# Two-layer gated transformer on eight cores: w1 rounded by multiply and add, its signs on ScalarE, sums over w2 on VectorE

### What does this kernel compute?

```python
x = x + tanh(g_xattn[0]) * L0_xattn(layernorm(x), ctx_512, ...)   # 16 heads of 16, output times w_out.T
x = x + tanh(g_ffn[0])   * L0_ffn(layernorm(x), w1, b1, w2, b2)
x = x + tanh(g_xattn[1]) * L1_xattn(layernorm(x), ctx_512, ...)   # latent attention, 16 heads of 128
x = x + tanh(g_ffn[1])   * L1_ffn(layernorm(x), ...)              # 64 experts, top 8, and a shared one

def L0_ffn(x, w1, b1, w2, b2):
    h = gelu(bitlinear(x, w1, b1))
    return bitlinear(h, w2, b2)

def bitlinear(x, w, b):
    return act_quant(x) @ weight_quant(w).T + b

def act_quant(x):
    scale = 127.0 / clip(max(abs(x), axis=-1), 1e-5)
    return clip(round(x * scale), -128, 127) / scale

def weight_quant(w):                              # w1 is 1024 x 256, w2 is 256 x 1024
    scale = 1.0 / clip(mean(abs(w)), 1e-5)
    return clip(round(w * scale), -1, 1) / scale  # -1, 0 or 1
```

### What does the change do?

GpSimd rounds w1 in two halves of 1024 columns, each by one multiply-and-add in place, instead of three instructions over 2048 columns; ScalarE takes the signs, which clip to -1, 0 and 1. The sums of absolute values of w2 move from ScalarE to VectorE, around the second normalisation of the attention's output; TensorE's sum of them over partitions moves ahead of the folds of "norm". The folds are spread over other points, banks and copying engines (the entry after a point in FOLDED is the number of folds done by then), four fillers are added after the first scores, and the fillers of "y" go from five to one.

```diff
-FOLDED = {"set 1": 1, "set 2": 2, "set 3": 3, "set 4": 4, "norm": 8, "h1": 11, "turned": 12, "y": 16}
+FOLDED = {"set 1": 1, "set 2": 2, "set 3": 4, "set 4": 5, "norm": 9, "h1": 12, "turned": 13, "y": 16}
...
-FOLD_BANK = (7, 7, 7, 3, 7, 4, 5, 3, 7, 6, 3, 1, 7, 6, 3, 1)
-FOLD_BY_DVE = (7, 8, 9, 13, 15)
-
-WARM = {"start": 24, "attn": 3, "norm": 1, "gelu": 4, "y": 5, "router": 10}
+FOLD_BANK = (7, 7, 7, 3, 4, 7, 5, 3, 4, 7, 6, 3, 1, 7, 6, 3)
+FOLD_BY_DVE = (7, 8, 9, 10, 13, 15)
+
+WARM = {"start": 24, "scores": 4, "attn": 3, "norm": 1, "gelu": 4, "y": 1, "router": 10}
...
             nc.gpsimd.memset(unround[:], -ROUND).then_inc(unround_ready, 1)
             g.wait_ge(w_scale_ready, 1)
-            w1_cols = w_raw[:, 0]
-            own(nc.gpsimd.tensor_scalar(w1_cols, w1_cols, w_scale[:, 0:1], -1.0, ALU.mult, ALU.max))
-            own(nc.gpsimd.tensor_scalar(w1_cols, w1_cols, 1.0, ROUND, ALU.min, ALU.add))
-            nc.gpsimd.tensor_scalar(ternary[:, 0:KD * HID], w1_cols, -ROUND, None, ALU.add).then_inc(wq_ready, 1)
+            for n in range(KD):
+                cols = w_raw[:, 0, n * HID:(n + 1) * HID]
+                nc.gpsimd.tensor_scalar(cols, cols, w_scale[:, 0:1], ROUND, ALU.mult, ALU.add).then_inc(w_rounded, 1)
...
-            absolutes(2)
-            absolutes(3)
+
+            def signs(n, rounded, lo, hi):
+                act.wait_ge(w_rounded, rounded)
+                return nc.scalar.activation(ternary[:, n * KD * HID + lo:n * KD * HID + hi], w_raw[:, n, lo:hi], ACT.Sign,
+                                            bias=unround[:])
+
+            act.wait_ge(unround_ready, 1)
+            signs(0, 1, 0, HID)
+            signs(0, 2, HID, KD * HID).then_inc(wq_ready, 1)
+            warm(ACT.Sqrt)
             copy_folds("set 4")
-            warm(ACT.Sqrt)
...
-            act.wait_ge(unround_ready, 1)
-            act.wait_ge(w_rounded, 1)
-            nc.scalar.activation(ternary[:, KD * HID:], w_raw[:, 1], ACT.Sign, bias=unround[:]).then_inc(wq_ready, 1)
+            signs(1, KD + 1, 0, KD * HID).then_inc(wq_ready, 1)
...
             scores(0)
+            keep_clock(WARM["scores"], bank[7])
             scores(1)
             def weight_sum(n):
                 pe.wait_ge(ones_ready, 2)
-                pe.wait_ge(w_abs_done, 2 * n + 2)
+                pe.wait_ge((w_abs_act, w_abs_dve)[n], 2)
...
             last.then_inc(wout_done, 1)
+            weight_sum(1)
             folds("norm")
             pe.wait_ge(oT_sb, 2)
-            weight_sum(1)
             keep_clock(WARM["norm"], bank[0])
...
+            def w2_absolutes(n):
+                dve.wait_ge(w2_in, 16)
+                nc.vector.tensor_reduce(w_abs[:, 2 + n:3 + n], w_raw[:, 1, n * HID:(n + 1) * HID], AX.X, ALU.add,
+                                        apply_absolute_value=True).then_inc(w_abs_dve, 1)
+
...
                 evacuate_pT(s)
+            w2_absolutes(0)
             normalise_sets(1)
+            w2_absolutes(1)
             dve.wait_ge(wout_done, 1)
```

More of the change, by code:

```diff
@@ L408, in flamingo_core @@
         oT_sb, wout_done, x1_done = (sem(n) for n in ("oT_sb", "wout_done", "x1_done"))
-        w_abs_done, w_sum_ready, w_scale_ready, w_rounded, unround_ready, wq_ready, x_biased_ready = (
-            sem(n) for n in ("w_abs_done", "w_sum_ready", "w_scale_ready", "w_rounded", "unround_ready", "wq_ready",
+        w_abs_act, w_abs_dve, w_sum_ready, w_scale_ready, w_rounded, unround_ready, wq_ready, x_biased_ready = (
+            sem(n) for n in ("w_abs_act", "w_abs_dve", "w_sum_ready", "w_scale_ready", "w_rounded", "unround_ready", "wq_ready",
                              "x_biased_ready"))
@@ L632, in absolutes @@
             def absolutes(n):
-                act.wait_ge((w1_in, w2_in)[n // 2], 16)
+                act.wait_ge(w1_in, 16)
                 spare = qk[:, HP // 2:].rearrange("p h c -> p (h c)")[:, 0:HID]
                 if n > 0:
[L637 to L640, removed]
+                    act.wait_ge(w_abs_act, n)
+                nc.scalar.activation(spare, w_raw[:, 0, n * HID:(n + 1) * HID], ACT.Abs, accum_out=w_abs[:, n:n + 1]
+                                     ).then_inc(w_abs_act, 1)
             for s in range(SETS + 1):
@@ L805, in folds @@
                     pe.wait_ge(fold_in[p], 16)
-                    if FOLD_BANK[n] == 3:
+                    if FOLD_BANK[n] in (2, 3):
                         pe.wait_ge(negmax_ready, QH)
```

### Where does the old version spend its time?

One profiled execution on the slowest core, in us unless ns is written; L12 is line 12 of the kernel. 1 busy time (PEld: TensorE's weight loads), 2 busy tenths in 40 slices (PEclk: granted clock), 3 DMA queues, 4 the chain that ended last, 5 costly groups with the idle time before them and its releaser, 6 DMA issues.

```text
span 154.9 us, 2656 instructions; the slowest of 8 cores (153.5 to 154.9 us)
## 1 busy us (share of the span) xinstructions
PE 134.3 (87%) x908; PEld 100.4 (65%) x912; DVE 91.2 (59%) x227; ACT 81.5 (53%) x183; POOL 51.5 (33%) x60
## 2 busy tenths in 40 slices
PE   6977999950139997799999999999799999999993
PEld 2335579630017665677888788794577888888881
DVE  0847654699509442357566467444564787878721
ACT  3418984970008383054553623477747776766430
POOL 4370005999999000226524654039100000000000
PEclk9997899998555999999999999999999999999999
DMA  4899999999999999999620541000000000000000
GB/s 83 203 326 325 305 324 329 325 326 306 340 332 342 335 321 311 342 349 335 222 110 0 203 144 63 2 0 4 0 0 0 2 4 0 0 0 0 0 0 34
DMA packets 6476, 25.74 MB, mean 166 GB/s; under 512 B 1088, under 2 KB 1600, under 8 KB 6208
## 3 DMA queue, kind: packets, MB, share of 16 engines
q1 hardware_dynamic: 6048, 25.35, 50.3%
q10 hardware_dynamic: 416, 0.23, 0.9%
HBM read 25.45 MB, written 0.13 MB: 165 GB/s over the span
## 4 chain that ended last, share of the span: by engine, by line
PE 76%; POOL 13%; DVE 5%; ACT 3%; issue 2%; POOLq 0%; DVEq 0%
PE pair_bank L1124 15%; PE pair_bank L1149 9%; PE pair_bank L999 8%; PE pair_bank L825 6%; PE pair_bank L1060 5%; POOL w_raw L512 5%; POOL w_raw L513 5%; PE pair_bank L987 4%; PE pair_bank L1020 4%; POOL ternary L514 3%; PE pair_bank L780 3%; PE pair_bank L1034 3%; PE pair_bank L1078 3%; PE pair_bank L1044 2%; PE pair_bank L1138 2%; PE pair_bank L789 2%
## 5 line engine op out<-in xcount | busy, mean ns | idle before, releaser
L549 POOL TENSOR_TENSOR own_cos<-own_cos,partner_sin 128x384 f32<-128x384 f32 x7 | 7.0, 996 | 29.2 <-DVE partner_sin L1329 29.2
L825 PE MATMUL pair_bank<-filler 128*128 128x512 bf16 x43 | 12.9, 452 | 1.7 <-POOL filler L472 1.3
L999 PE MATMUL pair_bank<-q_heads,query_raw 128*96 128x128 f32 (+2 forms) x80 | 13.0, 291 | 1.4 <-DVE partner_sin L1329 0.9
L999 PEld LDWEIGHTS pair_bank<-q_heads,query_raw 128*96 128x96 f32 (+2 forms) x80 | 9.0, 146 | 5.5 <-issue 2.2
L1395 DVE TENSOR_TENSOR act_u<-silu,pair_bank 128x256 f32<-128x256 f32 x16 | 6.7, 421 | 9.4 <-ACT silu L751 9.4
L512 POOL TENSOR_SCALAR w_raw<-w_raw,w_scale 128x2048 f32<-128x2048 f32 x1 | 7.2, 7170 | 14.2 <-DVE w_scale L1247 14.2
L386 POOL TENSOR_TENSOR own_low<-own_quads,w_high 128x256 fp32r<-128x256 f32 x12 | 8.4, 725 | 8.6 <-ACT w_high L723 8.6
L568 ACT ACT_TABLE_LOAD x8 | 10.3, 1283 | 1.9 <-issue 1.7
L825 PEld LDWEIGHTS pair_bank<-filler 128*128 128x128 bf16 x47 | 5.2, 116 | 8.6 <-issue 4.3
L683 ACT ACTIVATE probs_all<-pair_bank,lneg 128x256 f32<-128x256 f32 x16 | 6.7, 471 | 7.2 <-DVE lneg L1337 7.2
L1324 DVE TENSOR_TENSOR own_cos<-pair_bank,c_sb 128x384 f32<-128x384 f32 x8 | 4.5, 558 | 10.1 <-PE pair_bank L999 10.1
(11 more groups left out here) (227 smaller groups left out, 347.3 us busy)
## 6 DMA issues: line engine op xcount, KB each, us to landing
fold_raw<-fold_w SPq DMA_DIRECT2D x8, 576.0 KB, 17.7
fold_raw<-experts SPq DMA_DIRECT2D x6, 768.0 KB, 17.4
query_raw<-query_w SPq DMA_DIRECT2D x8, 448.0 KB, 20.2
own_quads<-experts SPq DMA_DIRECT2D x4, 768.0 KB, 19.9
query_raw<-experts SPq DMA_DIRECT2D x4, 768.0 KB, 5.4
w_raw<-w SPq DMA_DIRECT2D x2, 1024.0 KB, 10.7
w_raw<-experts SPq DMA_DIRECT2D x2, 768.0 KB, 10.5
par<-params SPq DMA_DIRECT2D x1, 640.0 KB, 24.2
```

The costliest lines, as they stand in the source:

```text
L549: nc.gpsimd.tensor_tensor(own_cos[p % 2][:], own_cos[p % 2][:], partner_sin[p % 2][:], ALU.add).then_inc(roped, 1)
L825: nc.tensor.matmul(free_bank, filler[:, 0:P], filler[:], start=True, stop=True)
L999: last = nc.tensor.matmul(bank[2][lo:hi, f * P:(f + 1) * P], w[:, at:at + hi - lo], q[:, j], start=True, stop=True)
```

### What were the times without the change?

| | us |
|---|---|
| median of 3 runs | 156.56 (156.35 to 156.71) |
| the profiled execution's own time | 156.97 |
| its span on the slowest core (all cores 153.5 to 154.9) | 154.9 |
| first matmul of the feed-forward layer (L937) | 45.01 |
| first matmul of the latent attention (L987) | 59.11 |
| first matmul of the experts (L1124) | 111.53 |

### What was expected?

The prediction took GpSimd's rounding of w1 as the wait before the feed-forward layer; gains of 10, 1.2 and about 1 us, less 0.8 us, gave 156.6 - 11.4 = 145.2 us, range 143.0 to 148.7.

### Did it help?

Run time went down by 8.3%.

| | before | after |
|---|---|---|
| median, us | 156.57 (156.35 to 156.71, 4 runs) | 143.5 (143.34 to 143.64, 4 runs) |
| ratio | | 0.9166, 95% interval 0.915 to 0.9182 |
| the profiled execution's own time | 156.97 | 143.34 |
| its span, slowest core (all cores) | 154.9 (153.5 to 154.9) | 141.2 (140.6 to 141.2) |
| granted clock, mean over the span, by core | 0.934 to 0.955 | 1.000 on all |

A forecast was written before the change was run, and what follows sets the result against it.

The forecast's parts named there:

- The main cause: Before the w1 matmuls: three GpSimd instructions (7.18, 7.09, 5.39 us) replaced by about 2 us on GpSimd, 2 us of signs.
- GpSimd blocks VectorE: Rounding of 256 activation columns, 6.18 us on VectorE behind GpSimd's second instruction, was put at 0.4 us once unblocked.
- The first matmul over w1: Start of the feed-forward layer: estimated at 35 us instead of 45.01, 10 us gained, then limited by the activations' chain.
- 0.6 us late: Activations' chain before the w1 matmuls: ends about 0.6 us later than possible, from two w2 sums and one more fold.
- From there to the latent attention: From w1 matmuls to first latent matmul: 1.2 us from clock and folds, about 1 us from fewer folds and fillers.
- 1.0 forecast: Before the latent attention: one fold and four fillers fewer give about 1 us.
- 1.2 forecast: Around the w1 matmuls: TensorE at full clock instead of 0.5, with folds moved ahead, gives 1.2 us more.
- The 0.8 us for tighter queues of TensorE: A loss of 0.8 us set against the gains, for tighter TensorE queues.
- The sums over w2: Two sums moved to VectorE, counted as added work that, with one more fold, ends the activations' chain 0.6 us late.
- The strongest way to the other side: Earlier latent stage meets expert weights still in transfer, ScalarE stalls, gain lost: 157.2 us; chance of slower by over 0.2%: 0.03.

### Why was the prediction right, and what it left out?

The prediction said 145.2 us in a range of 143.0 to 148.7; the kernel took 143.5 us, down from 156.57, a gain of 13.1 us where 11.4 were forecast.

**The main cause was named rightly: the form of the GpSimd instructions that rounded w1.** Three instructions of 7.17, 7.09 and 5.38 us over 128x2048 stood in a row between the scale of w1 and the first matmul of the feed-forward layer; the changed kernel needs 2.21 us. With the three kept, but each written as a multiply and an add (which leaves out the clip), they took 1.97, 1.90 and 1.90 us, and the whole kernel 144.87 us, with nothing else changed: 11.6 us less. With the old three put back into the changed kernel it took 155.0 us. So neither contention nor the number of passes made them slow. The step that carried this, to price the new instruction by the row of the same form over w2 (1.97 us) and not by its slower neighbours, was right.

The Trainium skill bears on it with "GPSIMD Engine Reference", section "Engine selection", which calls operations with one input "roughly line-rate" on GpSimd. The trace agrees for multiply and add (1.97 us for 2048 columns, 0.96 ns a column) and disagrees for multiply and maximum (7.17 us, 3.5 ns a column).

**GpSimd blocks VectorE: right, and now tested.** The prediction read this from one row, the rounding of the activations, which took 6.18 us and ended 0.15 us behind a GpSimd instruction. With that instruction cut into eight pieces the row took 0.35 us, at the same place in its chain. Rows of other lengths end alike: whichever GpSimd instruction was under way, VectorE's row ended 0.14 to 0.15 us behind it. One of them is the normalisation of the same 256 columns in the kernel before, 1.42 us long, while GpSimd's first instruction ended at 32.23:

```profile
30.95 1.42 DVE L1265 TENSOR_SCALAR xn<-x_sb,mv 128x256 f32<-128x256 f32 x1
```

With the old rounding put back into the changed kernel that row took 0.67 us, and 0.35 in the changed kernel, where GpSimd was done. A reduction with one input ran undisturbed beside GpSimd (0.42 us). In the changed kernel the rounding of the activations took 0.35 us. Alone this was worth nothing here: in the run with the pieces the matmuls over w1 still waited for GpSimd, and the time rose to 159.13 us.

The Trainium skill says the same in "SBUF — State Buffer", section "SBUF: two separate sides": the port pair that the two engines share is an exclusive lock, held for the whole instruction. The traces agree: the rows held by GpSimd ended 0.14 to 0.15 us behind its instruction, however long they had been held.

**The first matmul over w1: forecast at 35 us, measured at 33.93.** The prediction had the chain of the activations end 0.6 us late, for two sums over w2 on VectorE and one fold more ahead of it. A delay came, of 0.76 us: the residual after the first attention started 5.65 us after the scale of w1 (24.01 to 29.66), against 4.89 us before (24.79 to 29.68). But it was the fold's: with the old folds and fillers put back, and the sums still on VectorE, the residual came 4.9 us after the scale on seven of eight cores (5.61 on the other), and with the changed folds 5.65 us on all.

The scale itself came 0.8 us sooner, and the prediction had no term for that. On these two cores 0.5 of it stood already at the first transposes (9.23 against 8.73 us, a start that differs by 0.7 us and more among the cores of one run). The other 0.3 lies between these and the scale, a stretch that took 15.3 to 16.4 us by core before (15.9 in the mean) and 15.3 on every core after. This is the work of the four fillers after the first scores, which were left out of the sum: a mis-sized step. Without them the kernel took 144.26 us, 0.8 us more, and on its slowest core TensorE's granted clock was 0.50 from 13 to 16 us, where it is 1.00 with them. They matter more than their mean, because the metric is the slowest core: the dip came on six of eight cores, and without them the spans of the profiled execution were 0.45 us longer in the mean but 1.0 us longer at their longest (142.2 against 141.2).

What is left of the 1.1 us lies behind the residual. The normalisation in that chain fell from 1.42 to 0.35 us; the prediction named only the rounding as blocked. How much of this its 35 us held cannot be told, since it does not give their working.

**From there to the latent attention: forecast 2.2 us gained less 0.8 given back, measured 2.6 us** (14.10 us before, 11.48 after). With the old folds and fillers put back the stretch took 12.38 us, so fewer of them brought 0.9 us (1.0 forecast). The other 1.7 us (1.2 forecast) go with the clock: the four matmuls over w1 took 1.86 us at 0.5 and 1.04 at 1.0, and the first fold behind them 1.49 and 0.94. These are the slowest cores; on the others the stretch took 12.8 to 13.9 us before. The 0.8 us for tighter queues of TensorE was not lost anywhere: with 8.36 of 9.00 us busy from 25 to 34 us that queue is full, but the activations were ready only 0.3 us before its last fold ended.

**The sums over w2 were judged by their cost alone.** The prediction counted them as a burden for VectorE, where they delayed nothing. With the rounding changed alone, and the sums left on ScalarE, the kernel took 146.91 us; with the sums moved as well, and with them the order of two smaller steps, it took 144.78. ScalarE's signs and the root behind them would otherwise come too late: VectorE waited 1.63 us for that root. So the gain should appear only once GpSimd is no longer the wait, which would explain why all parts but the rounding were worth just 1.5 us by themselves, and the parts do not add up to 13.1 us (9.6 + 1.5).

**The strongest way to the other side did not come about.** The prediction feared that the earlier latent attention would run into expert weights still being transferred, and stall ScalarE on them. The latent attention started 13.7 us earlier, and the expert weights kept streaming at 0.9 of the transfer engines or more until about 78 us. The wait came, but it was short: ScalarE stood 1.71 us, until 48.66 us, for the first of them on the slowest core (0.9 to 2.7 us by core), where before it did not wait. TensorE did not feel it there: its second and third groups of latent matmuls came 3.08 and 7.18 us behind the first, as before (3.08 and 7.17). Behind the first latent matmul the kernel was only shifted: the 13.7 us gained at the first latent matmul are the 13.7 us by which the span is shorter.

### What carries over to other kernels?

Look for a row of the same operation form before you price an instruction, above all on GpSimd, where a form with a maximum or minimum took over three times as long as a multiply and an add. A clip to -1 and 1 behind a rounding can be left to a sign on another engine, if that engine has room in front of what the next chain needs; making that room is part of the change. Where the slowest of several cores is the metric, a stretch with a wavering clock costs its worst core, so a few fillers there can be worth more than their mean effect shows.

### What did the runs show of the hardware that was not expected?

- An add with no second operation, from fp32 to bf16, took GpSimd 5.38 us over 128x2048; with a multiply by 1.0 put before it, 1.90 us.
- Cutting a GpSimd instruction in eight pieces, each waited for, raised it from 7.09 to 9.21 us: a piece took 1.06 us, and about 0.1 us lay between two.
- A VectorE instruction held by GpSimd shows as busy, not as waiting: 6.18, 1.42 and 0.67 us for the same 128x256 work that took 0.35 us unhindered.
- With four matmuls (1.04 us) in a gap of 1.58 us TensorE ran at 1.00 in the stretch that followed, on all cores; without them it ran at 0.50 to 0.68 from 13 to 16 us on six cores, and at 1.00 on two.
